# The diagonal tiles of a graph kernel's score matrices are finished by GpSimd in two operations each, instead of by VectorE in one

## Chip, cores and metric

One Trainium2 chip, one core. The metric is the device time of one execution in microseconds (us), the median of several runs. Engines are called by their names in the profile: PE (TensorE matmul), PEld (its weight load), DVE (VectorE), ACT (ScalarE), POOL (GpSimd), SP (SyncE, which issues the DMAs here).

## The reference, cut to what matters

Eight batches of 1024 nodes with 512 features go through one layer. Two score matrices of 1024x1024 are made, one a cosine (called L in the kernel), one a Gaussian kernel (G). Both are masked by the adjacency matrix without its diagonal, each row is divided by its sum, and the two are mixed.

```python
h = relu(layernorm(x))
z_l = h @ W_lang.T;  z_g = h @ W_grav.T;  v = h @ W_V.T
zn = z_l / max(norm(z_l), EPS)
A_l = max(zn @ zn.T, 0) * not_eye
d2 = max(sq + sq.T - 2 * z_g @ z_g.T, 0)        # sq = sum(z_g * z_g)
A_g = exp(-d2 / (2 * sigma**2)) * not_eye
K_l = A_l * adj / max(rowsum, EPS);  K_g = A_g * adj / max(rowsum, EPS)
K = w * K_l + (1 - w) * K_g
out = x + (K @ v) @ W_O.T
```

## The kernel before, in words

A score matrix is symmetric, so only its upper triangle is made: 36 tiles of 128x128 for each of L and G, held in the buffer `tri` (`tri_at(m, i, j, n)` is n tiles of matrix m from row tile i, column tile j on). Each fp32-like product is three matmuls of 16-bit halves, so every result in a PSUM bank is split into a high half (ACT) and a low half (DVE) before it is used again.

Five engines run hand-written queues and wait for one another by semaphores. For each batch, PE makes in this order: the 16 diagonal tiles ("diag"), the values ("v" pieces 0 to 7), and the tiles off the diagonal in 20 pieces ("off" 0 to 19: for row i first L, then G, each cut at four tiles; row 0 is pieces 0 to 3, row 1 pieces 4 to 7, row 2 begins with piece 8). Then come the 16 "z" pieces of the next batch in turn with the eight products K @ v of this one. The text calls the batches 0 to 7. Batch 7 is the last and has no next batch.

All these pieces share a ring of four PSUM banks (`PM = 4`). Piece off 4 goes into the bank of off 0, off 8 into that of off 4, so PE waits for `off_done` of the piece four before.

`off_done` is raised by DVE after `finish`, line 994, one scalar_tensor_tensor: score times (L) or minus (G) a column value `col` and then a row value `rows`. `rows` is a [128, 2x1024] copy of a vector that goes through DRAM (lines 473 and 478) and raises `rows_loaded`. The diagonal tiles are finished on DVE by the same line, each ahead of the first off piece of its row and matrix, those of row 7 in `corner`.

Between off 0 and off 4 the same engines prepare the input of the next batch. For each row tile i of x: `statistics(i)` on DVE (lines 836 to 839), `layernorm(i)` on POOL (five tiny operations, lines 583 to 590), `make_h(i)` on ACT (line 662), its high half on ACT (line 671, `high_h`), its low half on DVE (line 828, `low_h`), and a transposing DMA (line 431). ACT's queue there is: high_h 4, make_h 5, high_h 5, make_h 6, high_h 6, make_h 7, `exp_row(0)` (line 799, after off 3), high_h 7. DVE's queue: low_h 4, statistics 6, off 0, low_h 5, statistics 7, off 1, off 2, low_h 6, off 3, low_h 7, off 4.

```python
H_AT = {("v", 3): 0, ("v", 4): 1, ("v", 5): 2, ("v", 6): 3, ("v", 7): 4, ("off", 0): 5, ("off", 2): 6, ("off", 3): 7}
```

POOL's queue for a batch is: four copies of the diagonal's words, a power, layernorm 0 and 1 of the next batch, four additions that complete the diagonal tiles (line 635), layernorm 2 to 7, and then `split_planes`, copies of the triangle's columns which SP transposes (line 527) and ACT merges (line 785) into the lower half of the rows. `mask` (lines 920 to 931) multiplies a whole row by the adjacency and sums it.

Of the kernel before, what the change touches and what calls it, by code (L numbers as in the profile page):

```python
# [50 lines left out]
def gnn_kernel(nc, x, adj, w_lang, w_grav, w_v, w_o, gate_logit, log_sigma, out):  # L51
# [92 lines left out]
    with ExitStack() as ctx:  # L144
# [3 lines left out]
        def sem(name):  # L148
            return ctx.enter_context(nc.semaphore(name))
# [90 lines left out]
        lo_ready = {k: sem(f"{k}_lo") for k in ("v", "h", "z")}  # L240
        cross_full, half_ready = sem("cross_full"), sem("half_ready")
        half_split, half_begun, half_landed = sem("half_split"), sem("half_begun"), [sem(f"half_landed{k}") for k in range(DG)]
        half_turned, diag_whole = sem("half_turned"), sem("diag_whole")
        diag_copied, off_done = sem("diag_copied"), sem("off_done")
        sq_ready, nrm_ready = sem("sq_ready"), sem("nrm_ready")
        col_ready, colT_full, colT_ready = sem("col_ready"), sem("colT_full"), sem("colT_ready")
        row_written, rows_loaded = sem("row_written"), sem("rows_loaded")
        corner_done, exp_ready = sem("corner_done"), sem("exp_ready")
        planes_ready, plane_landed = sem("planes_ready"), sem("plane_landed")
        plane_begun, merged = sem("plane_begun"), [sem(f"merged{m}") for m in (L, G)]  # L250
        raw_full, raw_masked = sem("raw_full"), sem("raw_masked")
# [131 lines left out]
        def by_plane(ap):  # L383

            return ap.rearrange("p (w j n) -> p w j n", w=2, j=HB)

        def four(ap):

# [171 lines left out]
        @block.gpsimd  # L560
        def _(pool):
            nc.gpsimd.memset(half_neg[:, :], -0.5)
            nc.gpsimd.memset(half_pos[:, :], 0.5)
            nc.gpsimd.memset(ln_eps[:, :], LN_EPS)
            nc.gpsimd.memset(h_scale[:, :], H_SCALE)
            nc.gpsimd.memset(h_scale_neg[:, :], -H_SCALE)
            nc.gpsimd.memset(ident[:, :], 0.0).then_inc(consts_ready, 1)
            pool.wait_ge(consts_ready, 1)
            nc.gpsimd.affine_select(out=ident[:, :], in_=ident[:, :], compare_op=ALU.not_equal, fill=1.0, base=0,
                                    pattern=[[-1, P]], channel_multiplier=1).then_inc(ident_ready, 1)  # L570
            steps = [0]

            def step(ins):

                steps[0] += 1
                ins.then_inc(pool_step, 1)
                return steps[0]

            def layernorm(b, i):

                s = ln[:, i, :]
                pool.wait_ge(stats_ready, nth(T, b, i))
                k = step(nc.gpsimd.tensor_tensor(s[:, 0:1], mv[:, i, 1:2], ln_eps[:, :], ALU.add))
                pool.wait_ge(pool_step, base(b) + k)
                k = step(nc.gpsimd.tensor_tensor(s[:, 0:1], s[:, 0:1], half_neg[:, :], ALU.pow))
                pool.wait_ge(pool_step, base(b) + k)
                nc.gpsimd.tensor_tensor(s[:, 1:2], s[:, 0:1], h_scale[:, :], ALU.mult)
                k = step(nc.gpsimd.tensor_tensor(s[:, 2:3], s[:, 0:1], h_scale_neg[:, :], ALU.mult))
                pool.wait_ge(pool_step, base(b) + k)
                nc.gpsimd.tensor_tensor(s[:, 3:4], mv[:, i, 0:1], s[:, 2:3], ALU.mult).then_inc(ln_ready, 1)  # L590

            def base(b):
                return b * (3 * T)

            for i in range(T):
                layernorm(0, i)

            def clear_diagonal(b, i):

                n, turn = adj_turn(b, i)  # L600
                pool.wait_ge(adj_loaded[n], 16 * turn)
                d = adjm[:, n, i % T * P:(i % T + 1) * P]
                nc.gpsimd.affine_select(out=d, in_=d, compare_op=ALU.not_equal, fill=0.0, base=0,  # L603
                                        pattern=[[-1, P]], channel_multiplier=1).then_inc(adj_ready[n], 1)

            for i in range(AB):
                clear_diagonal(0, i)

            def split_planes(b, m, i):

                if i > 1:
                    pool.wait_ge(plane_landed, 16 * nth(T - 1, b, i - 2))
                if m == L:
                    pool.wait_ge(off_done, nth(OFF, b, off_piece(L, i - 1, i)))
                else:
                    pool.wait_ge(exp_ready, nth(T, b, i - 1))
                for j, n, words in column(m, i):
                    ins = nc.gpsimd.tensor_copy(planes_of(plane, m, i)[:, :, j:j + n, :], words)  # L618
                if m == G:
                    ins.then_inc(planes_ready, 1)  # L620

            def batch(b, last):
                for k in range(DG):
                    pool.wait_ge(half_ready, nth(DG, b, k))
                    nc.gpsimd.tensor_copy(by_plane(half_planes(0, k)), diag_words(k)).then_inc(half_split, 1)  # L625
                pool.wait_ge(sq_ready, nth(2, b, 0))
                nc.gpsimd.tensor_tensor(nrm[:, :], sq[:, L, :], half_pos[:, :], ALU.pow).then_inc(nrm_ready, 1)
                if not last:
                    steps[0] = 0
                    for i in range(2):  # L630
                        layernorm(b + 1, i)
                for k in range(DG):
                    pool.wait_ge(sq_ready, nth(2, b, k // 2))
                    pool.wait_ge(half_turned, nth(DG, b, k))
                    nc.gpsimd.tensor_tensor(diag_at(k), diag_at(k), four(half_turned_at(k)), ALU.add).then_inc(diag_whole, 1)
                if not last:
                    for i in range(2, T):
                        layernorm(b + 1, i)
                if not last:
                    for m in (L, G):  # L640
                        split_planes(b, m, 1)
                for i in range(AB, T if last else T + AB):
                    if not last and i < T:
                        for m in (L, G):
                            split_planes(b, m, i)
                    clear_diagonal(b, i)

            for b in range(B - 1):
                batch(b, False)
            batch(B - 1, True)  # L650


        @block.scalar
        def _(act):
# [137 lines left out]
            def exp_row(b, i):  # L792

                if i < T - 1:
                    act.wait_ge(off_done, nth(OFF, b, max(k for k in range(OFF) if off_pieces[k][1] == i)))
                else:
                    act.wait_ge(corner_done, nth(1, b, 0))
                t = tri_at(G, i, i, T - i)
                nc.scalar.activation(t, t, ACT.Exp, scale=beta[:, 0:1]).then_inc(exp_ready, 1)  # L799

# [7 lines left out]
        def _(dve):  # L808
# [99 lines left out]
            def mask(b, i, m, last):  # L908
# [13 lines left out]
                for piece, (pm, pi, j, n) in enumerate(raw_pieces):  # L922
                    if (pm, pi) == (m, i) and last:

                        dve.wait_ge(raw_full, piece + 1)
                        nc.vector.scalar_tensor_tensor(masked(m, i)[:, j * P:(j + n) * P], raw_at(piece, last)[0][:, 0:n * P], scalar,
                                                       row[:, j * P:(j + n) * P], op, ALU.mult,
                                                       accum_out=part[:, i, m, j // HB:j // HB + 1]).then_inc(raw_masked, 1)
                if m == G:
                    dve.wait_ge(exp_ready, nth(T, b, i))  # L930
                ins = nc.vector.scalar_tensor_tensor(masked(m, i)[:, i * P:N], tri_at(m, i, i, T - i), scalar,
# [20 lines left out]
            def batch(b, last):  # L952
# [40 lines left out]
                    op = ALU.mult if m == L else ALU.subtract  # L993
                    return nc.vector.scalar_tensor_tensor(tri_at(m, i, j, n), src, col[:, m, i:i + 1], rows[:, m, j * P:(j + n) * P], op, op)  # L994

                def corner(b):
                    finish(L, T - 1, T - 1, 1, tri_at(L, T - 1, T - 1, 1))
                    finish(G, T - 1, T - 1, 1, tri_at(G, T - 1, T - 1, 1)).then_inc(corner_done, 1)
                    dve.wait_ge(corner_done, nth(1, b, 0))

                for kind, k in order(last)[DG + 3:]:
                    if kind == "v":
                        if last and k == T - V_LATE:
                            corner(b)
                            combine(b, 1)
                            low_row(b, 1)
                        low("v", b, k, where["v", k][0])
                        if k in late_v(last):
                            mask(b, 2, late_v(last)[k], last)
                        if last and k == T - 1:  # L1010
                            combine(b, 2)
                    if kind == "off":
                        m, i, j, n = off_pieces[k]
                        if k == 0:
                            dve.wait_ge(col_ready, nth(1, b, 0))
                            dve.wait_ge(rows_loaded, 16 * (b + 1))
                            dve.wait_ge(diag_whole, nth(DG, b, DG - 1))
                        if j == i + 1:
                            finish(m, i, i, 1, tri_at(m, i, i, 1))
                        dve.wait_ge(full["off"], nth(OFF, b, k))  # L1020
                        ins = finish(m, i, j, n, where["off", k][0][:, 0:n * P])
                        ins.then_inc(off_done, 1)
# [8 lines left out]
                        if k + 2 < T:  # L1031
                            statistics(k + 2, b)
                if not last:
                    corner(b)
                    combine(b, 1)
                ahead = rows_ahead(last)
                for s in range(T + 1):
# [252 lines left out]
```

## Time and profile before

| | |
|---|---|
| median of 3 runs | 1233.2 us (1231.27 to 1233.73) |
| the profiled execution's own time | 1230.93 us |
| its span in the profile | 1229.2 us |
| PE busy | 1214.0 us (99%) |
| DVE busy | 860.7 us (70%) |
| ACT busy | 558.5 us (45%) |
| POOL busy | 343.3 us (28%) |
| granted TensorE clock | full (1.0) |

The span runs from the first to the last instruction that the profile shows. Busy shares are means over stages that have different limits; PE's end times are modelled, so successive matmuls overlap a little in the records.

### The profile page before, as it was taken

The page shows a single profiled execution, that of the slowest core. Times are in us where ns is not written, and L with a number is a line of the kernel's source. Part 1 is how long each engine was busy: PE and PEld are TensorE (multiplying, and loading weights), DVE is VectorE, ACT ScalarE, POOL GpSimd, SP SyncE. Part 2 cuts the span into 40 slices and gives each one's busy share as a digit, 9 for nine tenths or more (in the row PEclk, how much of TensorE's full clock was granted, in tenths as well). Part 3 has the DMA queues.
Part 4 walks back from the last instruction along what each step waited for, and adds up shares of the span by engine and source line. Part 5 has one row for each costly group of instructions (what it writes and reads, how often), then busy time and mean ns, then how long its engine had stood idle before and what let it go on. Part 6 is the DMA issues. An engine that isn't in the chain of part 4 may idle for free.

```text
span 1229.2 us, 18757 instructions
## 1 busy us (share of the span) xinstructions
PE 1214.0 (99%) x6963; PEld 628.1 (51%) x6963; DVE 860.7 (70%) x2041; ACT 558.5 (45%) x705; POOL 343.3 (28%) x649
## 2 busy tenths in 40 slices
PE   8999999999999999999999999999999999999998
PEld 4554544555445554556445454454544555445653
DVE  4566876678767777468865687756876568765784
ACT  4344455444545445354462645525455444543331
POOL 3025221421405323052231513233221432403000
PEclk9999999999999999999999999999999999999999
DMA  7026488574885659573786648865488565874257
GB/s 290 2 35 141 92 176 195 140 157 106 191 185 140 140 116 211 149 177 86 156 201 178 140 94 172 196 155 138 95 181 199 126 143 113 190 188 105 52 121 187
DMA packets 370811, 180.10 MB, mean 147 GB/s; under 512 B 334752, under 2 KB 334880, under 8 KB 369696
## 3 DMA queue, kind: packets, MB, share of 16 engines
q1 hardware_dynamic: 370720, 178.90, 63.0%
q8 instruction: 55, 0.90, 0.3%
q14 instruction: 36, 0.29, 0.1%
HBM read 79.69 MB, written 16.84 MB: 79 GB/s over the span
## 4 chain that ended last, share of the span: by engine, by line
PE 86%; DMA 5%; DVE 4%; ACT 2%; issue 1%; SPq 1%; POOL 0%; POOLq 0%; DVEq 0%
PE bank L1090 59%; PE bank L1243 25%; DMA hT<-hn 2%; DMA planeT<-plane 2%; ACT mask_g L776 1%; PE bank L1144 1%; DMA row_dram<-colT 1%; PE bank L1077 1%; DVE hn L828 1%; DVE v L822 0%; SPq L422 0%; DVE W L853 0%; DMA tri<-in_L_gnn_W_O_dram 0%; SPq L431 0%; ACT mask_l L790 0%
## 5 line engine op out<-in xcount | busy, mean ns | idle before, releaser
L1090 PE MATMUL bank<-zT 128*128 128x128 f16 (+3 forms) x2944 | 352.2, 282 | 3.3 <-DVE tri L994 3.3
L1090 PE MATMUL bank<-hT,W 128*128 128x512 f16 x1536 | 341.7, 379 | 0.7 <-issue 0.7
L1090 PEld LDWEIGHTS bank<-zT 128*128 128x128 f16 x2944 | 229.8, 98 | 127.8 <-DVE tri L994 5.2
L1243 PE MATMUL bank<-v,KT 128*128 128x512 f16 x1152 | 256.3, 379 | 0.1
L1090 PEld LDWEIGHTS bank<-hT,W 128*128 128x128 f16 x1536 | 150.0, 98 | 179.6 <-issue 1.5
L618 POOL COPY plane<-tri 128x256 uint16<-128x256 uint16 (+3 forms) x182 | 140.8, 810 | 238.0 <-DMA planeT<-plane 224.7
L1243 PEld LDWEIGHTS bank<-v,KT 128*128 128x128 f16 x1152 | 112.5, 98 | 135.7 <-DVE xr L1063 0.6
L790 ACT ACTIVATE mask_l<-mask_l,wr 128x1024 f32<-128x1024 f32 x64 | 73.5, 1148 | 227.4 <-DVE wr L940 227.4
L1090 PE MATMUL bank<-W,hT 128*128 128x512 f16 x768 | 168.5, 379 | 0.0
L822 DVE TENSOR_TENSOR zT<-bank,zT 128x512 f16<-128x512 f32 x128 | 87.4, 687 | 92.5 <-ACT zT L657 92.5
L945 DVE SCALAR_TENSOR_TENSOR mask_l<-mask_g,wr,mask_l 128x1024 f32<-128x1024 f32 x64 | 86.4, 1351 | 52.1 <-ACT mask_l L790 51.4
L603 POOL TENSOR_SCALAR_AFFINE_SELECT adjm<-adjm 128x128 f32<-128x128 f32 x64 | 27.7, 434 | 329.1 <-DMA adjm<-in_adj_dram 325.1
L1090 PEld LDWEIGHTS bank<-W,hT 128*128 128x128 f16 x768 | 74.8, 98 | 87.1
L657 ACT ACTIVATE zT<-bank 128x512 f16<-128x512 f32 x128 | 70.3, 582 | 87.5 <-PE bank L1090 87.5
L994 DVE SCALAR_TENSOR_TENSOR tri<-bank,col,rows 128x512 f32<-128x512 f32 (+3 forms) x160 | 90.7, 582 | 17.8 <-PE bank L1090 17.6
L799 ACT ACTIVATE tri<-tri,beta 128x1024 f32<-128x1024 f32 (+3 forms) x64 | 49.3, 771 | 87.2 <-DVE tri L994 87.1
L1063 DVE SCALAR_TENSOR_TENSOR xr<-bank,vun,xr 128x512 f32<-128x512 f32 x64 | 47.7, 745 | 57.4 <-PE bank L1243 49.3
L1243 PE MATMUL bank<-v,rows 128*128 128x512 f16 x384 | 85.5, 379 | 0.8 <-DVE xr L1063 0.8
L785 ACT ACTIVATE mask_l<-planeT 128x256 uint16<-128x256 uint16 (+6 forms) x49 | 66.0, 1347 | 33.8 <-DMA planeT<-plane 33.7
L625 POOL COPY plane<-tri 128x1024 uint16<-128x1024 uint16 x24 | 24.9, 1042 | 173.7 <-DVE tri L960 173.7
L828 DVE TENSOR_TENSOR hn<-xl,hn 128x512 f16<-128x512 f32 x56 | 41.7, 744 | 44.4 <-ACT hn L671 44.4
L822 DVE TENSOR_TENSOR v<-bank,v 128x512 f16<-128x512 f32 x64 | 43.1, 681 | 39.7 <-ACT v L657 39.7
(100 smaller groups left out, 1158.9 us busy)
## 6 DMA issues: line engine op xcount, KB each, us to landing
adjm<-in_adj_dram SPq DMA_DIRECT2D x64, 512.0 KB, 3.8
xr<-in_x_dram SPq DMA_DIRECT2D x64, 256.0 KB, 3.0
out_dram<-xr SPq DMA_DIRECT2D x64, 256.0 KB, 2.3
xl<-in_x_dram SPq DMA_DIRECT2D x56, 256.0 KB, 3.7
rows<-row_dram SPq DMA_DIRECT2D x8, 1024.0 KB, 5.6
v<-in_x_dram SPq DMA_DIRECT2D x4, 512.0 KB, 9.7
planeT<-plane SPq DMA_TRANSPOSE x73, 4.5
tri<-in_L_gnn_W_O_dram SPq DMA_DIRECT2D x4, 256.0 KB, 3.5
```

The lines of the kernel that those rows point to most:

```text
L618: ins = nc.gpsimd.tensor_copy(planes_of(plane, m, i)[:, :, j:j + n, :], words)
L657: nc.scalar.activation(split_target(kind, k, HI), split_source(kind, where), ACT.Copy).then_inc(hi_ready[kind], 1)
L785: nc.scalar.activation(halves(masked(m, i)[:, 0:i * P].bitcast(U16).rearrange("p (j f) -> p j f", j=i)), planes_of(planeT, m, i), ACT.Copy ...
L790: nc.scalar.activation(masked(L, i), masked(L, i), ACT.Copy, scale=wr[:, i % 2, L:L + 1]).then_inc(lscaled, 1)
L799: nc.scalar.activation(t, t, ACT.Exp, scale=beta[:, 0:1]).then_inc(exp_ready, 1)
L822: nc.vector.tensor_tensor(split_target(kind, k, LO), split_source(kind, where), split_target(kind, k, HI), ALU.subtract).then_inc(lo_ready ...
L828: nc.vector.tensor_tensor(hn_part(i, LO), xl[:, i % XL, :], hn_part(i, HI), ALU.subtract).then_inc(lo_ready["h"], 1)
L945: nc.vector.scalar_tensor_tensor(masked(L, i), masked(G, i), wr[:, i % 2, G:G + 1], masked(L, i), ALU.mult, ALU.add).then_inc(k_ready, 1)
L994: return nc.vector.scalar_tensor_tensor(tri_at(m, i, j, n), src, col[:, m, i:i + 1], rows[:, m, j * P:(j + n) * P], op, op)
L1063: nc.vector.scalar_tensor_tensor(xr[:, i % 2, :], product_bank(i, last)[:, :], vun[:, 0:1], xr[:, i % 2, :], ALU.mult, ALU.add).then_inc(o ...
L1090: last = nc.tensor.matmul(dst, lhs(pl), rhs(pr), start=at == 0, stop=at == n - 1)
L1243: last = nc.tensor.matmul(product_bank(i, last_batch)[:, :], KT_of[i % KN][:, pl, j, :], v[:, pr, j, :], start=at == 0, stop=at == T * len ...
```

## The change

POOL finishes all 16 diagonal tiles of a batch, each in two tensor_tensor operations (first with the column value, broadcast along the row, then with `rows`), with a wait of its own between the two (`diag_step`). Rows 0 to 3 are done four tiles at a time (`finish_group`), rows 4 to 7 tile by tile (`finish_tile`). The groups stand in POOL's queue behind layernorm 5. Behind them come layernorm 6, the two tiles of row 4, layernorm 7, and the tiles of rows 5, 6 and 7, and only then `split_planes`. `finish` of a diagonal tile and `corner` are gone from DVE. `exp_row` on ACT and `mask` of L on DVE now also wait for `diag_done`.

```diff
+        DONE = 2 + 2 * (T - HB)
+        def done_at(m, i):
+            return m if i < HB else 2 + 2 * (i - HB) + m
...
+            def finish_diagonal(b, n, m, t, c, r):
+
+                op = ALU.mult if m == L else ALU.subtract
+                if n == 0:
+                    pool.wait_ge(diag_whole, nth(DG, b, DG - 1))
+                    pool.wait_ge(col_ready, nth(1, b, 0))
+                nc.gpsimd.tensor_tensor(t, t, c, op).then_inc(diag_step, 1)
+                if n == 0:
+                    pool.wait_ge(rows_loaded, 16 * (b + 1))
+                pool.wait_ge(diag_step, nth(DONE, b, n))
+                nc.gpsimd.tensor_tensor(t, t, r, op).then_inc(diag_done, 1)
...
+            def finish_group(b, m):
+                c = col[:, m, 0:HB].unsqueeze(2).to_broadcast([P, HB, P])
+                finish_diagonal(b, done_at(m, 0), m, diag_at(m * HALF), c, four(rows[:, m, 0:BANK]))
+            def finish_tile(b, m, i):
+                finish_diagonal(b, done_at(m, i), m, tri_at(m, i, i, 1), col[:, m, i:i + 1].to_broadcast([P, P]), rows[:, m, i * P:(i + 1) * P])
...
                 if not last:
-                    for i in range(2, T):
+                    for i in range(2, T - 2):
                         layernorm(b + 1, i)
+                finish_group(b, L)
+                finish_group(b, G)
+                for i in range(HB, T):
+                    if not last and i < T - 2:
+                        layernorm(b + 1, i + 2)
+                    finish_tile(b, L, i)
+                    finish_tile(b, G, i)
...
-                else:
-                    act.wait_ge(corner_done, nth(1, b, 0))
+                act.wait_ge(diag_done, nth(DONE, b, done_at(G, i)))
                 t = tri_at(G, i, i, T - i)
...
+                if m == L:
+                    dve.wait_ge(diag_done, nth(DONE, b, done_at(L, i)))
...
-                            dve.wait_ge(diag_whole, nth(DG, b, DG - 1))
-                        if j == i + 1:
-                            finish(m, i, i, 1, tri_at(m, i, i, 1))
```

On POOL, before, this stands from the end of layernorm 5 (its last operation, the first row) to the first plane copies, in a batch that has a next one:

```order
L590 TENSOR_TENSOR ln<-mv,ln 128x1
L583 TENSOR_TENSOR ln<-mv,ln_eps 128x1
L585 TENSOR_TENSOR ln<-ln,half_neg 128x1
L587 TENSOR_TENSOR ln<-ln,h_scale 128x1
L588 TENSOR_TENSOR ln<-ln,h_scale_neg 128x1
L618 COPY plane<-tri 128x256 x2
```

In the change the same place reads so (the layernorm's lines are 7 higher, lines 635 and 639 are the two operations of a finish):

```order
L597 TENSOR_TENSOR ln<-mv,ln 128x1
L635 TENSOR_TENSOR tri<-tri,col 128x4x128
L639 TENSOR_TENSOR tri<-tri,rows 128x4x128
L590 TENSOR_TENSOR ln<-mv,ln_eps 128x1
L592 TENSOR_TENSOR ln<-ln,half_neg 128x1
L594 TENSOR_TENSOR ln<-ln,h_scale 128x1
L595 TENSOR_TENSOR ln<-ln,h_scale_neg 128x1
L635 TENSOR_TENSOR tri<-tri,col 128x128
L639 TENSOR_TENSOR tri<-tri,rows 128x128
L625 COPY plane<-tri 128x256 x2
```

Left out are repeats: four group operations stand ahead of layernorm 6, four tile operations between layernorm 6 and 7, and twelve between layernorm 7 and the plane copies, which had followed layernorm 7 at once.

On DVE, before, from the last operation of the statistics of row tile 6 through off 0, low_h 5 and statistics 7 to off 1:

```order
L839 BN_AGGR mv<-stats 128x2
L994 SCALAR_TENSOR_TENSOR tri<-tri,col,rows 128x128
L994 SCALAR_TENSOR_TENSOR tri<-bank,col,rows 128x512
L828 TENSOR_TENSOR hn<-xl,hn 128x512
L836 BN_STATS stats<-xl 128x6
L994 SCALAR_TENSOR_TENSOR tri<-bank,col,rows 128x384
```

and in the change:

```order
L873 BN_AGGR mv<-stats 128x2
L1030 SCALAR_TENSOR_TENSOR tri<-bank,col,rows 128x512
L862 TENSOR_TENSOR hn<-xl,hn 128x512
L870 BN_STATS stats<-xl 128x6
L1030 SCALAR_TENSOR_TENSOR tri<-bank,col,rows 128x384
```

The rows `tri<-tri` are gone, here and ahead of off 2, 4, 6 and so on; nothing else moves on DVE, and ACT, SP and PE keep their order.

## Rows read from the trace of the kernel before

**Rows 1.** The page's first part: busy time of each engine.

```profile
PE 1214.0 (99%) x6963; PEld 628.1 (51%) x6963; DVE 860.7 (70%) x2041; ACT 558.5 (45%) x705; POOL 343.3 (28%) x649
```

**Rows 2.** Timeline of PE, the off pieces: start, duration, count, [idle before].

```profile
102.98 9.24 PE L1090 MATMUL bank<-zT 128*128 128x512 f16 x48
113.20 27.53 PE L1090 MATMUL bank<-zT 128*128 128x512 f16 x192 [0.98 <-DVE tri L994]
251.43 36.60 PE L1090 MATMUL bank<-zT 128*128 128x512 f16 x240
398.73 36.60 PE L1090 MATMUL bank<-zT 128*128 128x512 f16 x240
851.23 27.53 PE L1090 MATMUL bank<-zT 128*128 128x512 f16 x192 [1.38 <-DVE tri L994]
999.49 7.97 PE L1090 MATMUL bank<-zT 128*128 128x512 f16 x48 [0.79 <-DVE tri L994]
1007.66 19.73 PE L1090 MATMUL bank<-zT 128*128 128x512 f16 x144 [0.20 <-DVE tri L994]
```

**Rows 3.** Timeline of DVE, batch 2, from low_h 4 to off 4.

```profile
404.94 0.69 DVE L828 TENSOR_TENSOR hn<-xl,hn 128x512 f16<-128x512 f32 x1 [4.13 <-ACT hn L671]
406.39 0.35 DVE L994 SCALAR_TENSOR_TENSOR tri<-tri,col,rows 128x128 f32<-128x128 f32 x1
406.66 0.75 DVE L994 SCALAR_TENSOR_TENSOR tri<-bank,col,rows 128x512 f32<-128x512 f32 x1
410.17 0.68 DVE L828 TENSOR_TENSOR hn<-xl,hn 128x512 f16<-128x512 f32 x1
413.33 0.69 DVE L828 TENSOR_TENSOR hn<-xl,hn 128x512 f16<-128x512 f32 x1 [1.96 <-ACT hn L671]
414.21 1.14 DVE L994 SCALAR_TENSOR_TENSOR tri<-bank,col,rows 128x512 f32<-128x512 f32 x2
```

**Rows 4.** Timeline of POOL, batch 2: layernorm 6, layernorm 7, a plane copy.

```profile
406.54 0.26 POOL L583 TENSOR_TENSOR ln<-mv,ln_eps 128x1 f32<-128x1 f32 x1 [5.84 <-DVE mv L839]
408.91 0.19 POOL L583 TENSOR_TENSOR ln<-mv,ln_eps 128x1 f32<-128x1 f32 x1 [0.45 <-DVE mv L839]
410.21 0.69 POOL L590 TENSOR_TENSOR ln<-mv,ln 128x1 f32<-128x1 f32 x1
412.84 0.40 POOL L618 COPY plane<-tri 128x256 uint16<-128x256 uint16 x1 [1.61 <-ACT tri L799]
```

**Rows 5.** Timeline of ACT, batch 2: make_h 6, make_h 7, exp_row 0.

```profile
408.50 0.81 ACT L662 ACTIVATE xl<-xl,ln 128x512 f32<-128x512 f32 x1 [2.04 <-POOL ln L590]
410.93 0.81 ACT L662 ACTIVATE xl<-xl,ln 128x512 f32<-128x512 f32 x1 [0.90 <-POOL ln L590]
411.65 1.13 ACT L799 ACTIVATE tri<-tri,beta 128x1024 f32<-128x1024 f32 x1
```

**Rows 6.** Timeline of DVE, batch 1: off 4 and off 5.

```profile
267.36 1.14 DVE L994 SCALAR_TENSOR_TENSOR tri<-bank,col,rows 128x512 f32<-128x512 f32 x2
```

**Rows 7.** SP's issue of the rows in batch 2, and line 478's landings.

```profile
397.75 0.34 SPq L478 DMA_DIRECT2D rows<-row_dram  x1
...
DMA to landing us min/median/max: 4.6/5.6/5.7
```

**Rows 8.** Line 635, the additions on POOL: minimum, median, maximum ns.

```profile
L635 POOL TENSOR_TENSOR tri<-tri,mask_g x32: 1256/1270/1733, 92.9 to 1126.2; 128x512 f32<-128x512 f32 x32
```

**Rows 9.** Timeline of POOL and DVE, batch 0: four additions, low_h 1.

```profile
92.86 5.41 POOL L635 TENSOR_TENSOR tri<-tri,mask_g 128x512 f32<-128x512 f32 x4
...
97.23 1.59 DVE L828 TENSOR_TENSOR hn<-xl,hn 128x512 f16<-128x512 f32 x1
```

**Rows 10.** Timeline of ACT, batch 2: exp_row 1, behind a plane merge.

```profile
418.35 1.02 ACT L799 ACTIVATE tri<-tri,beta 128x896 f32<-128x896 f32 x1
```

**Rows 11.** The chain that ended last, in order of time, at the last values.

```profile
1170.16 5.19 PE bank L1090 x24
...
1175.38 0.03 ACT v L657
```

More of the change, by code:

```diff
@@ L242, in gnn_kernel @@
         half_split, half_begun, half_landed = sem("half_split"), sem("half_begun"), [sem(f"half_landed{k}") for k in range(DG)]
-        half_turned, diag_whole = sem("half_turned"), sem("diag_whole")
+        half_turned, diag_whole, diag_done = sem("half_turned"), sem("diag_whole"), sem("diag_done")
+        diag_step = sem("diag_step")
         diag_copied, off_done = sem("diag_copied"), sem("off_done")
@@ L247, in gnn_kernel @@
         row_written, rows_loaded = sem("row_written"), sem("rows_loaded")
-        corner_done, exp_ready = sem("corner_done"), sem("exp_ready")
+        exp_ready = sem("exp_ready")
         planes_ready, plane_landed = sem("planes_ready"), sem("plane_landed")
@@ L994, in finish @@
                     return nc.vector.scalar_tensor_tensor(tri_at(m, i, j, n), src, col[:, m, i:i + 1], rows[:, m, j * P:(j + n) * P], op, op)
[L996 to L999, printed above, removed]
                 for kind, k in order(last)[DG + 3:]:
@@ L1003, in batch @@
                         if last and k == T - V_LATE:
-                            corner(b)
                             combine(b, 1)
@@ L1033, in batch @@
                 if not last:
-                    corner(b)
                     combine(b, 1)
```

## The prediction

> **What bounds the kernel now.** I read the share of busy time first. PE is busy for 1214.0 us, 99% of the span [rows 1], so anything done by another engine costs or saves time only where PE waits for it. I then read PE's timeline for gaps. In a quiet batch nothing is left to win: batch 1 begins its off pieces at 251.43 and batch 2 at 398.73, 147.30 later, and all 240 matmuls stand in one row without a wait. Batches 0, 5 and 6 show a wait for DVE's line 994 in front of off 4, of 0.98, 1.38 and 0.79 us, and batch 6 one of 0.20 more in front of off 8 [rows 2]. The wait in batch 0 costs 1.15: from 102.98 to 251.43 is 148.45, against 147.30. The difference of 0.17 to the idle time shown is the modelled overlap of matmuls (102.98 + 9.24 is 112.22, and 0.98 on is 113.20).
>
> How near are the quiet batches to such a wait? Off 0 to 3 take 9.24 - 0.17 = 9.07, off 4 to 7 take 7.97 - 0.17 = 7.80, so in batch 2 off 8 is due at 398.73 + 16.87 = 415.60. DVE ends off 4 at 414.21 + 0.75 = 414.96 [rows 2, 3]. The slack is 0.64. In batch 1 it is 251.43 + 16.87 = 268.30 against 267.36 + 0.75 = 268.11, a slack of 0.19 [rows 2, 6]. In batch 6 it is nothing, since off 8 waited.
>
> What sets off 4? The reader should follow the releasers back in batch 2. DVE idles 1.96 us for ACT before low_h 7, which stands ahead of off 4 [rows 3]. ACT was in high_h 7 after exp_row 0 at 411.65, which directly follows make_h 7 at 410.93, and that waited 0.90 us for POOL's layernorm [rows 5]. Layernorm 7 ran from 408.91 to 410.90 and waited itself for DVE's statistics [rows 4]. So POOL's layernorm 7 is on the path to off 8, with less than 0.7 us of slack, and the change puts work right in front of it.
>
> **The change part by part.** *Removed from DVE*: a diagonal operation moves the next start on by 406.66 - 406.39 = 0.27 us [rows 3]. Sixteen are 4.3 us a batch, but only those between the releaser and off 4 count on the path: the one of row 1 of L, 0.27. The ones ahead of off 0 and off 2 shorten a stretch in which layernorm 7 or ACT comes last afterwards.
>
> *Added to POOL, groups*: four operations of 128x512. The nearest row is line 635, the same operation on the same tiles, 1.27 us [rows 8]; the broadcast column is not shown, and I take the same. The first starts when layernorm 5 ends, 5.84 us of idle time ahead of 406.54, at 400.7 [rows 4]. The second waits for the rows, issued at 397.75 and landed 5.6 later, at 403.35 [rows 7]. Three operations from there, with 0.05 between dependent ones, end near 407.2. Layernorm 6 started at 406.54 [rows 4], so it is late by 0.7.
>
> *Contention*: in batch 0 low_h 1 on DVE took 1.59 us and began at 97.23, inside the last of the four additions, which ended at 92.86 + 5.41 = 98.27 [rows 9]. Its own work is 0.69 [rows 3]; it got through after POOL's end. The reverse is there too: the last operation of layernorm 7 took 0.69, not 0.19, while low_h 6 ran [rows 3, 4]. In batch 2 low_h 4 starts at 404.94, inside the third group operation (404.6 to 405.9). It is pushed back by 0.9, and POOL's fourth operation waits 0.5 for it and ends at 407.7. Statistics 6 come at 407.35, layernorm 6 runs from 407.7 to 409.6 (406.54 to 408.50 before), 1.1 late. The Trainium skill, GPSIMD Engine Reference, section 8 (Key points), says that the interfaces to SBUF are shared and collide with VectorE instructions that have two SBUF inputs; the trace agrees with its 1.59 against 0.69. Were the sum made without such collisions, d below would be 0.6 us a batch less and the total 4.4 us less.
>
> *Added to POOL, tiles of row 4*: four operations of 128x128 ahead of layernorm 7. Between a 128x1 operation of 0.19 and a 128x512 one of 1.27 [rows 4, 8] a straight line gives 0.19 + 127 x 1.08 / 511 = 0.46. With two dependent steps four of them take 1.9. They end at 411.5 instead of the 408.91 at which layernorm 7 began. It takes about 1.8, to 413.3, instead of ending at 410.90: 2.4 late. Make_h 7, exp_row 0, high_h 7 and low_h 7 shift by the same. Low_h 7 then meets POOL's tile operations of rows 5 and 6, at most 0.46 each; I take 0.2. Off 4 shifts by d = 2.4 + 0.2 - 0.27 = 2.35.
>
> *What PE pays*: in the four quiet batches (1 to 4) d less a slack of 0.4 (the mean of 0.64 and 0.19), 1.95 each, 7.8 together. In batches 0, 5 and 6 PE waits already, the slack is between 0 (batch 6) and the others' 0.4, I take 0.2: 2.15 each, 6.45. The sum is 14.3 us, or 7 x d - 2.2.
>
> *Moved, hidden*: the plane copies come behind twelve more tile operations, 5.8 us, so the landing of the transposed planes comes some 6 us later and exp_row 1, 418.35 now, after them [rows 10]. Cover: DVE's mask of row 1 waits until about 425, then off 10 and 11 follow by 427.5, and PE wants off 10's bank only for off 14. Off 4 to 7 are 12 tiles wide and take 7.80; off 8 to 13 are 18 tiles wide, so 11.7. Off 14 is due at 407.80 + 19.5, and with the new stall near 429. If it were uncovered, it would cost what is missing there, 1 to 2 us a batch. SP's queue behind the plane transpose holds the adjacency load of row 2, which is not needed before row 2's mask. Exp_row 0's new wait is over at 407.7 plus nothing, before 414.
>
> *Last batch*: no layernorm stands there. The chain runs on PE until 1175.36 (1170.16 + 5.19) and only then passes to ACT [rows 11], far behind the last off piece. DVE's relief of 4.3 us ends ahead of that: nothing.
>
> *Bounds of what the trace does not show.* d has a floor if tile operations cost 0.3 and nothing collides: layernorm 6 on time, its end at 408.46, plus 1.3, so layernorm 7 at 409.8, 0.9 late, d = 0.6, 2 us in all. With 0.46 and no collision, layernorm 6 is 0.7 late, the tiles end at 411.1, layernorm 7 at 412.9, 2.0 late: d = 1.75, 10 us. If the broadcast operand makes each operation half again as dear, the groups add 1.9 and the tiles 0.9, d near 5.1, 34 us; as the same operation on the same tiles is line 635, I stay near 2.35.
>
> **The rivals.** (a) Forecast, d between 1.9 and 2.9: +11 to +18, 1243 to 1252, chance 0.52. (b) POOL mostly in time, d of 0.6 to 1.6: +2.5 to +9, 1236 to 1242. For it speaks the idle time of 5.84 us before layernorm 6 [rows 4], against it that the rows land at 403.35, only 3.2 us before 406.54, while three group operations take 3.8. Chance 0.17. (c) No change: POOL's work fits before the statistics and exp_row 0 stays bound by off 3. The three waits in front of off 4 lose 0.27 each, 0.8 us: 1232.4, chance 0.12. Against it: make_h 7 waits for POOL already [rows 5]. (d) Dearer POOL operations, or planes uncovered: above 1254, chance 0.13. (e) Faster: the 16 x 0.27 = 4.3 us that DVE sheds in the last batch reach the end, 1228.9. It decides if the chain's step at 1175.38 hung on DVE; it hangs on PE [rows 11]. Chance 0.06. The Trainium skill's section 4.1 (Engine selection) of the same page keeps elementwise work of two inputs on VectorE, since GpSimd is about half as fast; here the rows say 0.27 against 2 x 0.46, and the price matters only since it is on the path.
>
> **How the numbers follow.** The profiled execution took 1230.93, so 1245.2 in its terms; from the median of 1233.2 it is 1247.5. I say 1246. The range leaves out (c) and (e), 0.18, and the far part of (d): 1235 to 1255. A difference under 0.2%, 2.5 us, is about what a measurement of this kernel can't tell from none. Faster is (e), same is (c), slower the rest: 0.06, 0.12, 0.82.
>
> **What would show it.** PE's rows of off pieces split in each of batches 0 to 6, with idle times of 1 to 3.5 us in front of off 4 or off 8, released by DVE. The pitch between batches 1 and 2 grows from 147.30 to near 149. The group operations read near 1.27, the tile ones 0.46. Make_h 7 waits about 2 us longer for POOL, and off 4 ends 12.3 us behind the start of low_h 4's wait, not 10.0. PE's waits elsewhere, or none while the time grows, would make the reasons wrong; tile operations of 0.2, or layernorm 6 starting on time, would make the sum too large.

## The result, and the profile after

The change makes the kernel slower by 0.41%: the ratio to the kernel before is 1.0041, 95% interval 1.003 to 1.0052. The medians are 1237.46 us (14 runs, 1233.07 to 1241.21) and 1232.09 us for the kernel before (14 runs, 1228.5 to 1235.41), 5.4 us apart. The direction was the one forecast and the place too, but the size was not: 14.3 us were worked out and 1246 us forecast, 12.8 above the median before.

The page's first part, after. POOL has 103 us more to do than before and DVE 32 us less; PE is as busy as in [rows 1].

```profile
PE 1213.2 (98%) x6963; PEld 626.7 (51%) x6963; DVE 828.8 (67%) x1913; ACT 556.9 (45%) x705; POOL 445.9 (36%) x809
```

PE's timeline after, the off pieces (start, duration, count, idle time before and who ended it). These rows answer to [rows 2].

```profile
100.80 9.24 PE L1116 MATMUL bank<-zT 128*128 128x512 f16 x48
111.54 7.97 PE L1116 MATMUL bank<-zT 128*128 128x512 f16 x48 [1.49 <-DVE tri L1030]
120.18 19.73 PE L1116 MATMUL bank<-zT 128*128 128x512 f16 x144 [0.67 <-DVE tri L1030]
250.60 17.04 PE L1116 MATMUL bank<-zT 128*128 128x512 f16 x96
268.20 19.73 PE L1116 MATMUL bank<-zT 128*128 128x512 f16 x144 [0.55 <-DVE tri L1030]
398.62 9.24 PE L1116 MATMUL bank<-zT 128*128 128x512 f16 x48
408.05 7.97 PE L1116 MATMUL bank<-zT 128*128 128x512 f16 x48 [0.18 <-DVE tri L1030]
416.71 19.73 PE L1116 MATMUL bank<-zT 128*128 128x512 f16 x144 [0.68 <-DVE tri L1030]
...
853.11 7.97 PE L1116 MATMUL bank<-zT 128*128 128x512 f16 x48 [0.36 <-DVE tri L1030]
...
1130.23 19.63 PE L1116 MATMUL bank<-zT 128*128 128x512 f16 x108
```

In the kernel before, the same row of batch 7 reads

```profile
1127.73 19.63 PE L1090 MATMUL bank<-zT 128*128 128x512 f16 x108
```

Every one of batches 0 to 6 now has a wait in front of off 8 (the rows at 120.18, 268.20, 416.71 and their like in batches 3 to 6), of 0.55 to 0.68 us, released by DVE's line 1030, the former 994. Before, only batch 6 had one, of 0.20 [rows 2]. The waits in front of off 4 are there in three batches as before, but not the same ones: 1.49, 0.18 and 0.36 (batches 0, 2, 5) against 0.98, 1.38 and 0.79.

From off 0 of batch 0 to off 0 of batch 7 it is 1130.23 - 100.80 = 1029.43, and before 1127.73 - 102.98 = 1024.75: 4.68 us more. With 0.17 of overlap added to each wait, as in the prediction, the waits in front of off 8 cost 4.53 + 7 x 0.17 = 5.7 instead of 0.4, those in front of off 4 2.5 instead of 3.7. Two more waits in front of off 4, in batches 4 and 6, are too short to be listed: the row of off 0 to 7 takes 17.19 and 17.30 us there instead of 17.04, which is 0.4 more. Together this is 4.6 of the 4.68 us. The span itself grew by only 2.8 (1232.0 against 1229.2), since the head of this execution, up to off 0 of batch 0, happened to be 2.2 shorter.

The releasers of the wait in batch 2. POOL, from the landing of the rows to the end of layernorm 7 (lines 635 and 639 are the two operations of a finish; line 590 opens a layernorm, line 597 ends it):

```profile
403.67 1.26 POOL L639 TENSOR_TENSOR tri<-tri,rows 128x512 f32<-128x512 f32 x1 [1.77 <-DMA rows<-row_dram]
404.89 1.04 POOL L635 TENSOR_TENSOR tri<-tri,col 128x512 f32<-128x512 f32 x1
406.01 1.60 POOL L639 TENSOR_TENSOR tri<-tri,rows 128x512 f32<-128x512 f32 x1
407.57 0.19 POOL L590 TENSOR_TENSOR ln<-mv,ln_eps 128x1 f32<-128x1 f32 x1
...
408.48 0.19 POOL L594 TENSOR_TENSOR ln<-ln,h_scale 128x1 f32<-128x1 f32 x1
...
408.89 0.19 POOL L597 TENSOR_TENSOR ln<-mv,ln 128x1 f32<-128x1 f32 x1
409.03 0.40 POOL L635 TENSOR_TENSOR tri<-tri,col 128x128 f32<-128x128 f32 x1
409.51 0.46 POOL L639 TENSOR_TENSOR tri<-tri,rows 128x128 f32<-128x128 f32 x1
...
410.82 0.64 POOL L590 TENSOR_TENSOR ln<-mv,ln_eps 128x1 f32<-128x1 f32 x1
...
412.57 0.19 POOL L597 TENSOR_TENSOR ln<-mv,ln 128x1 f32<-128x1 f32 x1
```

ACT, where line 706 is high_h (4 here), line 697 make_h (7 here), line 833 exp_row, line 820 the plane merge:

```profile
404.74 0.63 ACT L706 ACTIVATE hn<-xl 128x512 f16<-128x512 f32 x1 [4.44 <-DMA hT<-hn]
...
412.80 0.81 ACT L697 ACTIVATE xl<-xl,ln 128x512 f32<-128x512 f32 x1 [2.15 <-POOL ln L597]
413.52 1.13 ACT L833 ACTIVATE tri<-tri,beta 128x1024 f32<-128x1024 f32 x1
...
423.66 0.49 ACT L820 ACTIVATE mask_l<-planeT 128x256 uint16<-128x256 uint16 x1 [8.49 <-DMA planeT<-plane]
424.02 1.02 ACT L833 ACTIVATE tri<-tri,beta 128x896 f32<-128x896 f32 x1
```

DVE, low_h 4, off 0, low_h 5, low_h 7, off 4 with off 5:

```profile
405.40 1.08 DVE L862 TENSOR_TENSOR hn<-xl,hn 128x512 f16<-128x512 f32 x1 [4.38 <-ACT hn L706]
...
407.24 0.75 DVE L1030 SCALAR_TENSOR_TENSOR tri<-bank,col,rows 128x512 f32<-128x512 f32 x1
407.91 0.68 DVE L862 TENSOR_TENSOR hn<-xl,hn 128x512 f16<-128x512 f32 x1
...
415.20 0.79 DVE L862 TENSOR_TENSOR hn<-xl,hn 128x512 f16<-128x512 f32 x1 [3.27 <-ACT hn L706]
415.91 1.13 DVE L1030 SCALAR_TENSOR_TENSOR tri<-bank,col,rows 128x512 f32<-128x512 f32 x2
```

Against [rows 3, 4, 5]: the start of low_h 4 is 0.46 later than before (405.40, 404.94), since ACT's high_h 4, which it follows, waits for a transposing DMA (the row at 404.74). Measured from it, layernorm 7 starts at +5.42 instead of +3.97, make_h 7 at +7.40 instead of +5.99, and off 4 ends (415.91 + 0.75) at +11.26 instead of +10.02. So d, the shift of off 4 in the prediction's sum, is 1.24 us. The other batches agree: after the change off 4 ends at +11.24 to +11.26 in six of the seven and at +11.43 in batch 4; before, it ended at +10.01 or +10.02 in five and at +10.23 and +10.65 in batches 1 and 6.

### The profile page after: what moved, and what is told of

It reads as the page before. It is cut to its first block, busy times and chain, and to the rows that moved or that the text cites. A ratio compares the mean times of both kernels' runs of the same rounds, so it can differ in the third digit from the quotient of the medians.

```text
span 1232.0 us, 18861 instructions
## 1 busy us (share of the span) xinstructions
PE 1213.2 (98%) x6963; PEld 626.7 (51%) x6963; DVE 828.8 (67%) x1913; ACT 556.9 (45%) x705; POOL 445.9 (36%) x809
## 4 chain that ended last, share of the span: by engine, by line
PE 71%; DMA 10%; POOL 5%; DVE 5%; ACT 4%; issue 3%; SPq 2%; POOLq 0%; DVEq 0%
PE bank L1116 45%; PE bank L1269 26%; DMA rows<-row_dram 3%; DMA planeT<-plane 3%; ACT mask_g L811 2%; POOL tri L639 2%; DMA row_dram<-colT 2%; SPq L429 1%; DVE v L856 1%; POOL tri L635 1%; DVE hn L862 1%; DMA out_dram<-xr 1%; DMA tri<-in_L_gnn_W_lang_dram 1%; SPq L438 1%; PE bank L1103 1%
## 5 line engine op out<-in xcount | busy, mean ns | idle before, releaser
L625 POOL COPY plane<-tri 128x256 uint16<-128x256 uint16 (+3 forms) x182 | 148.9, 856 | 223.0 <-DMA planeT<-plane 217.0
L610 POOL TENSOR_SCALAR_AFFINE_SELECT adjm<-adjm 128x128 f32<-128x128 f32 x64 | 23.9, 374 | 268.7 <-DMA adjm<-in_adj_dram 268.1
L862 DVE TENSOR_TENSOR hn<-xl,hn 128x512 f16<-128x512 f32 x56 | 45.2, 808 | 52.7 <-ACT hn L706 52.0
```

What stands on the lines that cost most here:

```text
L862: nc.vector.tensor_tensor(hn_part(i, LO), xl[:, i % XL, :], hn_part(i, HI), ALU.subtract).then_inc(lo_ready["h"], 1)
```

## The experiments

Each ratio is to the kernel before, with its 95% interval, from runs on the same chip.

**1. Layernorm 7 ahead of the tiles of row 4.**

```diff
-                for i in range(HB, T):
-                    if not last and i < T - 2:
-                        layernorm(b + 1, i + 2)
+                if not last:
+                    for i in range(T - 2, T):
+                        layernorm(b + 1, i)
+                for i in range(HB, T):
                     finish_tile(b, L, i)
```

> The change, but layernorm 7 stands ahead of the two tiles of row 4 in POOL's queue; all 16 tiles stay on POOL. Theory (layernorm 7 comes 1.4 us late behind the four tile operations, and off 4 with it): the lateness goes, make_h 7 waits for POOL under 1 us longer than before, PE has no wait of over 0.3 us in front of off 8, and the time is within 0.1% of the kernel before. Rival (POOL's operations cost by holding DVE at the shared port): the same operations still run beside DVE, so 0.3 to 0.5% slower than before, as the change was.

Measured: 0.9998 (0.9988 to 1.0008). The whole loss is gone with all 16 tiles still on POOL. PE's rows of this kernel show no wait in front of off 8 in any batch; what is left stands in front of off 4. Off 4 ends 9.87 to 9.90 us behind the start of low_h 4 in all seven batches, even a little sooner than before (10.02), while in the change it was 11.24 or more.

```profile
100.83 9.24 PE L1117 MATMUL bank<-zT 128*128 128x512 f16 x48
111.07 27.53 PE L1117 MATMUL bank<-zT 128*128 128x512 f16 x192 [0.99 <-DVE tri L1031]
249.29 36.70 PE L1117 MATMUL bank<-zT 128*128 128x512 f16 x240
396.68 9.24 PE L1117 MATMUL bank<-zT 128*128 128x512 f16 x48
406.93 27.53 PE L1117 MATMUL bank<-zT 128*128 128x512 f16 x192 [1.01 <-DVE tri L1031]
...
555.98 27.53 PE L1117 MATMUL bank<-zT 128*128 128x512 f16 x192 [1.58 <-DVE tri L1031]
```

**2. Only the groups on POOL** (rows 0 to 3; rows 4 to 7 on DVE).

```diff
+                        if j == i + 1 and i >= HB:
+                            finish(m, i, i, 1, tri_at(m, i, i, 1))
...
                     if not last and i < T - 2:
                         layernorm(b + 1, i + 2)
-                    finish_tile(b, L, i)
-                    finish_tile(b, G, i)
```

> POOL finishes rows 0 to 3 in groups only; rows 4 to 7 are back on DVE, and nothing stands between layernorm 6 and 7. Theory: layernorm 6 starts about 0.5 us late, layernorm 7 waits for DVE's statistics as before, within 0.1% of before. Rival (the group operations, 4.9 us ahead of layernorm 6, are what costs): 0.3% slower or more.

Measured: 0.9999 (0.9988 to 1.001). The four large operations, 4.9 us of POOL's time right ahead of layernorm 6, cost nothing that can be measured. Layernorm 6 starts 2.17 us behind low_h 4 instead of 1.60, as the theory had it, but off 4 ends at +9.85 or +9.86 in five of the seven batches (+10.18 and +10.27 in the other two).

**3. Only the tiles of rows 4 to 7 on POOL.**

```diff
+                        if j == i + 1 and i < HB:
+                            finish(m, i, i, 1, tri_at(m, i, i, 1))
...
-                finish_group(b, L)
-                finish_group(b, G)
```

> POOL finishes rows 4 to 7 only, at the places of the change; rows 0 to 3 are back on DVE. Theory: layernorm 7 is 1.4 us late behind the tiles of row 4 and off 4 by 1.4 to 1.7, so 0.4 to 0.7% slower than before, at least as slow as the change. Rival (the groups cost): within 0.1% of before.

Measured: 1.0066 (1.0052 to 1.008), at least as slow as the change. PE's row from off 8 on of batch 1 in this kernel:

```profile
270.03 19.73 PE L1118 MATMUL bank<-zT 128*128 128x512 f16 x144 [1.18 <-DVE tri L1029]
```

The waits in front of off 8 are 1.00 to 1.44 us, larger than the 0.55 to 0.68 of the change. The rows give the difference: layernorm 7 ends as late as in the change (7.33 or 7.34 us behind the start of low_h 4 in five batches, 7.34 to 7.37 in six batches there), but off 4 ends at +11.6 to +12.0 instead of +11.25. DVE has the tile of row 1 ahead of it again, and that operation moves off 4 on by 0.39 us here, not 0.27.

**The port.** The rival of the port is that GpSimd's operations cost by holding up DVE. Experiments 3 and 1 also settle this rival, in opposite ways. The row of low_h on DVE (56 operations; busy us, then mean ns) in the kernel before, then in experiment 3, where no group runs and the kernel is slow, and then in experiment 1, where the groups run and it is not:

```profile
L828 DVE TENSOR_TENSOR hn<-xl,hn 128x512 f16<-128x512 f32 x56 | 41.7, 744 | 44.4 <-ACT hn L671 44.4
```

```profile
L861 DVE TENSOR_TENSOR hn<-xl,hn 128x512 f16<-128x512 f32 x56 | 41.7, 744 | 54.4 <-ACT hn L704 54.3
```

```profile
L863 DVE TENSOR_TENSOR hn<-xl,hn 128x512 f16<-128x512 f32 x56 | 45.7, 817 | 44.3 <-ACT hn L707 43.6
```

In experiment 3 low_h takes the same 744 ns in the mean as in the kernel before. In experiment 1 it takes 817 ns beside POOL's operations, 4 us over the kernel, and no time is lost. On the path to off 4 the hold-up of low_h 7 is about 0.1 us in the change (0.79 against 0.69), less than a tenth of d.

**4. The change, with low_h 7 moved behind off 4.**

```diff
-    H_AT = {..., ("v", 7): 4, ("off", 0): 5, ("off", 2): 6, ("off", 3): 7}
+    H_AT = {..., ("v", 7): 4, ("off", 0): 5, ("off", 2): 6, ("off", 4): 7}
```

> The change, and the piece of row tile 7 (high_h, low_h) is moved behind off 4 in the queues of ACT and DVE, so that off 4 no longer waits for layernorm 7. Theory: the waits of 0.6 us in front of off 8 go, those in front of off 4 stay, and the time is 0 to 0.3% below the kernel before. Rival (port or the later planes): still 0.3% slower or more.

Measured: 0.9998 (0.9987 to 1.0008). The link from layernorm 7 to off 4 is cut and the loss is gone, with POOL's queue as the change has it. The hoped-for gain below the kernel before did not show.

**5. The kernel before with the same move.**

> The kernel before, with the piece of row tile 7 moved behind off 4 and nothing else. If off 4 had slack in most batches before (theory: 0.2 to 0.7 us), nothing is won: within 0.1%. If the time between before and the change with the same move (ratio 0.9998) hid a gain of DVE's relief, this one comes out slower than that by 0.1% or more.

Measured: 0.9991 (0.9977 to 1.0005). No clear gain, and it can't be told from experiment 4.

**6. Time in POOL's queue alone.** The kernel before, with four tiny operations between layernorm 6 and 7.

```diff
                     for i in range(2, T):
+                        if i == T - 1:
+                            for c in range(4):
+                                nc.gpsimd.tensor_tensor(idle[:, c:c + 1], ln_eps[:, :], half_neg[:, :], ALU.pow)
                         layernorm(b + 1, i)
```

> The kernel before, with four operations of 128x1 (a power, 0.55 us each, on a scratch tile) put between layernorm 6 and 7 on POOL; they hold no port for long and touch no work of others. Theory (only the time in POOL's queue counts): layernorm 7 comes about 1.6 us late, off 4 too, PE waits 1 us or more in front of off 8 in each of batches 0 to 6, 0.5 to 0.8% slower. Rival (port contention by large operations costs): within 0.1%.

Measured: 1.0081 (1.0065 to 1.0097). POOL in batch 2 (the four operations, then the start of layernorm 7), and PE there:

```profile
409.09 2.10 POOL L641 TENSOR_TENSOR idle<-ln_eps,half_neg 128x1 f32<-128x1 f32 x4
411.16 0.41 POOL L584 TENSOR_TENSOR ln<-mv,ln_eps 128x1 f32<-128x1 f32 x1
```

```profile
417.00 19.73 PE L1094 MATMUL bank<-zT 128*128 128x512 f16 x144 [0.88 <-DVE tri L998]
```

2.10 us of work on 128x1 operands, which touches nobody's data, does what the four tile operations do: off 4 ends at +11.33. The wait in front of off 8 is 0.88 or 0.89 in batches 0 to 5; 1 us or more was expected. In batch 6 there is none: after a wait of 2.05 in front of off 4 the granted clock was 0.67, and off 4 to 7 themselves ran longer. That the ratio is above the change's is mostly due to something else, as far as this profile shows: it has waits in front of off 4 in five batches, 6.1 us of idle time against 3.2 in three batches before, and the lower clock behind one of them. That these came with the added work is not shown.

**7 to 10. Off 0 is freed too.** Off 0 stands behind low_h 4 in DVE's queue, and low_h 4 (4.38 us of idle time in the row at 405.40 above) waits for ACT's high_h 4, which waits for a transposing DMA (4.44 us at 404.74). With row tiles 4, 5 and 7 one place later (6 stays behind off 2), off 0 stands ahead of low_h 4, and off 4 ahead of low_h 7:

```diff
-    H_AT = {..., ("v", 7): 4, ("off", 0): 5, ("off", 2): 6, ("off", 3): 7}
+    H_AT = {..., ("off", 0): 4, ("off", 1): 5, ("off", 2): 6, ("off", 4): 7}
```

First on the change (experiment 7):

> The change, and row tiles 4, 5, 6 and 7 stand behind off 0, 1, 2 and 4 (they stood behind v 7, off 0, 2 and 3). Theory: the waits in front of off 4 come from off 0 standing behind low_h 4, which waits for a transposing DMA; behind this move they go as well, in all batches, 2 to 4 us: 0.2 to 0.3% faster than before. Rival (rows_loaded or POOL set off 0 instead): no better than the move of tile 7 alone.

Measured: 0.9972 (0.9957 to 0.9987), median 1227.2 us. Then on the kernel before (experiment 8):

> The kernel before with the same move of row tiles 4 to 7. Theory: the same 0.2 to 0.3% faster than before, so that DVE's relief through GpSimd is worth nothing (under 0.1%) beside it. Rival (the relief counts once the waits are gone): the change with the move is faster than this by 0.1% or more.

Measured: 0.9958 (0.9944 to 0.9972), median 1225.76 us, more than the 0.2 to 0.3% expected. PE's rows show no wait in batches 0 to 6, with a pitch of 147.29 to 147.30:

```profile
100.96 36.60 PE L1090 MATMUL bank<-zT 128*128 128x512 f16 x240
248.25 36.60 PE L1090 MATMUL bank<-zT 128*128 128x512 f16 x240
```

DVE of the same kernel, batch 2: the diagonal tile and off 0 now come first and wait for the rows, low_h 4 follows.

```profile
401.16 0.35 DVE L994 SCALAR_TENSOR_TENSOR tri<-tri,col,rows 128x128 f32<-128x128 f32 x1 [3.49 <-DMA rows<-row_dram]
401.43 0.74 DVE L994 SCALAR_TENSOR_TENSOR tri<-bank,col,rows 128x512 f32<-128x512 f32 x1
402.81 0.69 DVE L828 TENSOR_TENSOR hn<-xl,hn 128x512 f16<-128x512 f32 x1 [0.64 <-ACT hn L671]
```

Experiment 7 still has layernorm 7 behind the tiles of row 4, and low_h 7, now behind off 4, held up the off pieces after it. PE waited in front of off 10 in two batches, 0.60 in batch 0 and 0.49 in batch 3:

```profile
121.76 16.47 PE L1116 MATMUL bank<-zT 128*128 128x512 f16 x120 [0.60 <-DVE tri L1030]
```

So both repairs were put into the change (experiment 9):

> The change with both repairs: layernorm 7 ahead of the tiles of row 4, and row tiles 4 to 7 behind off 0, 1, 2 and 4. Theory: with no wait of PE left in batches 0 to 6, DVE's relief can't show there; 0.3 to 0.4% faster than before and equal within 0.1% to the kernel before with the same move of the row tiles. Rival (DVE's relief is worth something in the last batch): 0.1% or more faster than that one.

Measured: 0.9957 (0.9943 to 0.9971), median 1225.88 us. And beside it, on the same chip, again the kernel before with the move alone (experiment 10):

> The kernel before with row tiles 4 to 7 behind off 0, 1, 2 and 4, again, on the chip of the run beside it, as its measure: 0.3 to 0.4% faster than before, and within 0.1% of the one beside it.

Measured: 0.9954 (0.9942 to 0.9965), median 1226.49 us. The two can't be told apart: taking the diagonal tiles off DVE is worth nothing that these runs resolve, whose intervals reach 0.1% to either side. That no wait of PE would be left was not quite so. Experiment 10 has one, of 0.68 in front of off 6 in batch 5, and in experiment 9 the late planes reach PE. In batch 0 DVE waits for the plane merge in ACT's line 821, and PE for DVE in front of off 14:

```profile
127.87 0.29 DVE L955 SCALAR_TENSOR_TENSOR mask_l<-mask_l,adjm 128x128 f32<-128x128 f32 x1 [3.77 <-ACT mask_l L821]
```

```profile
129.90 8.03 PE L1117 MATMUL bank<-zT 128*128 128x384 f16 x72 [0.27 <-DVE tri L1031]
```

Batches 3 and 6 show a trace of the same, 0.06 and 0.05 us of idle time at off 14. From off 0 of batch 0 to off 0 of batch 7 it is 1021.68 us in experiment 9, 1020.78 in experiment 8 and 1021.56 in experiment 10.

The kernel before with three entries of a table moved beats the kernel before by 0.4% and the change by about 0.8% (0.9958 against 1.0041).

## Why the prediction was right and wrong

**What bounds the kernel: right.** PE is the bound, and the slack in front of off 4 and off 8 is what decides. The slack taken for the quiet batches, 0.4 from two of them, was near: all four give 0.49 on average. Experiments 4, 6 and 7 move only queue places or add idle work, and the time follows PE's waits.

**The path through layernorm 7: right, and shown.** The chain layernorm 7, make_h 7, exp_row 0, high_h 7, low_h 7, off 4, off 8 was read off the trace before. It was cut at two places, between POOL's tiles and layernorm 7 (experiment 1) and between low_h 7 and off 4 (experiment 4). Each cut alone removes the loss. Experiment 6 makes the loss without the change.

**The size: wrong.** The failed step is the shift of off 4, "d = 2.4 + 0.2 - 0.27 = 2.35": 1.24 was measured. The mis-sized term is the 2.4 by which layernorm 7 would end late; it ended at 412.76 instead of 410.90, and 0.46 of that is the later low_h 4: 1.4 late. Nearly all of the difference lies one step further back, in layernorm 6, which was to end 1.1 late and ended 0.16 late. The parts in batch 2, from the rows above:

- *The lateness of layernorm 6.* I had 1.1 at its end. It started at 407.57, where 406.54 + 0.46 = 407.00 was due, so 0.57 late. It ended at 409.08 against 408.46 + 0.46, so 0.16 late. Before, its third operation took 0.55 us, while low_h 5 ran on DVE (407.32 to 408.00); after, it took 0.19. Starting later, the layernorm missed most of low_h 5. I had carried the held-up duration over as if it belonged to the operation. The rows before, which answer to those at 408.48 and 408.89:

```profile
407.50 0.55 POOL L587 TENSOR_TENSOR ln<-ln,h_scale 128x1 f32<-128x1 f32 x1
...
408.27 0.19 POOL L590 TENSOR_TENSOR ln<-mv,ln 128x1 f32<-128x1 f32 x1
```

- *The group operations.* Those with the column operand take 1.04 us, not 1.27. One of the three operations between the rows' landing and layernorm 6 is of this kind.
- *The collision with low_h 4.* I had 0.9 on DVE; low_h 4 took 1.08 instead of 0.69. It began half-way through the third operation (404.89 to 405.93), with 0.53 of it left; the prediction had it begin with 0.96 left. POOL's fourth operation took 1.60 instead of 1.26, so it lost 0.34, where I had 0.5.
- *The tiles of row 4.* 1.9 was worked out, from 409.03 to 410.86 it is 1.83: right. Before, the layernorm waited 0.45 there [rows 4], and this idle time covers a part, so 1.4 is what remains. The prediction took it off as well (1.1 + 1.9 less 0.4 is a start 2.6 late), so this term is not where it failed.
- *The collision of low_h 7.* 0.10 (0.79 against 0.69), not 0.2.

With 1.24 the prediction's own line, 7 x d - 2.2, gives 6.5 us; 5.4 is the difference of the medians and 4.68 that of the two profiles. Of the 4.68, the waits in front of off 8 are 5.3 more and those in front of off 4 are 0.7 less. The latter go with the time at which low_h 4 can start: before, this is 6.1 to 6.5 us behind off 0's first matmul in batches 1 to 4, which have no such wait, and 7.5 to 8.1 in batches 0, 5 and 6, where the transposing DMA released ACT's high_h 4 that much later. They differ from profile to profile: with the queues of row tiles as in the kernel before, three of seven batches have one in the profiles of both kernels and of experiments 1, 3 and 4, and five of seven in experiments 2, 5 and 6 (waits that the views list). To treat them as a fixed property of batches 0, 5 and 6 was wrong as well.

**The bounds.** The floor that was given, d = 0.6, and the collision-free 1.75 enclose the 1.24 that came. The central value took the collisions larger than they were.

**The signs.** PE's rows split in each of batches 0 to 6 in front of off 8, as was said, but the idle times are 0.55 to 0.68 there, not 1 to 3.5, and the pitch from batch 1 to 2 is 148.02, not near 149. Make_h 7 waits 2.15 instead of 0.90 us, 1.25 more and not 2. The prediction had named a layernorm 6 that is on time as the sign of a sum that is too large, and this is what came.

**The rivals.** (a), the forecast's mechanism, holds, but with a smaller d: the 1.24 and the 1237.46 us lie where rival (b) had them (d of 0.6 to 1.6, 1236 to 1242), which was given a chance of 0.17. (c), no change, is ruled out by the ratio. (d), uncovered planes: exp_row 1 came at 424.02 instead of 418.35 [rows 10], and DVE waited for the merge, as was expected, and PE did not. In experiment 1, where they are as late, they cost nothing that shows in the time either. But the cover is thin: once PE has no other wait, in experiment 9, they reach it with 0.27 us in one batch. (e), relief in the last batch: none, by experiments 9 and 10, which are equal. In the profile of the change, too, the last batch takes as long as before from its off 0 to the chain's last values: 1177.86 - 1130.23 = 47.63 against 1175.36 - 1127.73 = 47.63.

**The rule of the port.** The Trainium skill, GPSIMD Engine Reference, section 8, says that GpSimd and VectorE collide when the latter reads two SBUF inputs. The trace agrees (mean 817 or 744 ns for low_h with and without the groups), but a held-up operation costs only what it lacks in slack: nothing in experiment 1. I let it into the sum with 0.6 us a batch, which in seven batches is 4.2 (the prediction says 4.4), about half of what the sum was too large.

## What to carry to other kernels

When work is given to an engine with much idle time, ask what stands behind it in that engine's queue and who waits for that, and not how busy the engine is: 1.8 to 2.1 us in front of the wrong operation cost 0.4 to 0.8%, and the same operations one place later cost nothing. If the bound engine is 98% busy, price an edit by the slack in front of the few places where it could wait, and split the duration of a held-up operation into its own time and the hold-up first, since the second need not be there when the operation moves. And look at the order in which a queue takes its waits: here an operation that waits for a DMA stood ahead of one that the bound engine needed, and swapping them gave 0.4%, and moving work between engines gave nothing.

## What the runs showed of the hardware

A tensor_tensor on GpSimd whose second operand is a column broadcast along the row is cheaper than one with two full operands. In batch 2 above it is 1.04 against 1.26 us for 128x512 and 0.40 against 0.46 for 128x128. These are POOL's rows after for 128x512 (mean ns behind the busy time; the 1412 holds collisions such as the 1.60 at 406.01).

```profile
L639 POOL TENSOR_TENSOR tri<-tri,rows 128x512 f32<-128x512 f32 x16 | 22.6, 1412 | 16.0 <-DMA rows<-row_dram 15.4
L635 POOL TENSOR_TENSOR tri<-tri,col 128x512 f32<-128x512 f32 x16 | 16.7, 1041 | 0.1
```

After three waits of PE above 2 us, the clock granted to it fell. In experiment 2, batch 2 (its profile is of a run of 1233.35 us, the longest of twelve), PE waited 2.23 us in front of off 4. The columns are the stretch, its length, the busy time of PE, PEld, DVE, ACT and POOL with their counts, the granted clock and the DMA share:

```profile
406.00:408.30 2.30, 0.07 (x2) 0.02 (x2) 2.26 (x6) 0.85 (x2) 2.14 (x4) 1.00 0.69 190
408.30:412.00 3.70, 3.70 (x11) 1.39 (x12) 3.11 (x7) 2.12 (x3) 2.43 (x10) 0.63 0.67 125
412.00:416.00 4.00, 4.00 (x24) 2.36 (x23) 2.26 (x5) 1.74 (x3) 0.40 (x1) 0.92 0.36 66
```

A granted clock of 0.63 and then 0.92 means that PE ran for some us of this stretch at the lower of its two levels (1.2 of 2.4 GHz), and the 192 matmuls from off 4 on took 29.22 us instead of 27.53. The other two were a wait of 2.46 in experiment 5, with 0.60 granted in the 3.7 us behind it, and the 2.05 in batch 6 of experiment 6, with 0.67 in the 3.1 us behind it. A wait of 1.91 (experiment 3) left the clock at 1.00, and one of 2.42 in experiment 6 did too, so the length of the wait alone does not decide. Behind the 2.23 the clock cost 1.7 us more (29.22 - 27.53), so a wait in front of off 4 can cost nearly double what its idle time says.
